# A cross-attention and FP4 feed-forward layer: context loaded in quarters ahead of x, V's bias added on evacuation, and a new order on every engine

**Trace summary.** How to read it: one execution, slowest core, us unless ns; L and a number is a source line. 1 busy time by engine, 2 the same in 40 slices (tenths; PEclk the granted TensorE clock), 3 DMA queues, 4 the chain that set the end, 5 groups by cost and what they waited for, 6 DMA issues and landing times.

```text
span 146.6 us, 3288 instructions; the slowest of 8 cores (143.0 to 146.6 us)
## 1 busy us (share of the span) xinstructions
PE 123.4 (84%) x1271; PEld 70.3 (48%) x1271; DVE 106.4 (73%) x273; ACT 98.1 (67%) x142; POOL 13.3 (9%) x36
## 2 busy tenths in 40 slices
PE   0089999995994999879979899999999949999980
PEld 0055574543562555444545445454466524546750
DVE  1336778649868097299998737899895899999940
ACT  2104658888976969959999999999980038454320
POOL 3300000000200000000394003000000410000000
PEclk9999999999999689999999999999999999999996
DMA  3980899993375004134700000000000100000021
GB/s 86 226 302 23 183 271 259 286 311 102 79 159 158 7 16 93 38 72 96 255 16 0 0 4 0 0 7 0 4 0 0 36 2 0 0 0 7 0 74 51
DMA packets 6965, 11.81 MB, mean 81 GB/s; under 512 B 1056, under 2 KB 3360, under 8 KB 6944
## 3 DMA queue, kind: packets, MB, share of 16 engines
q1 hardware_dynamic: 6368, 10.62, 27.0%
q10 hardware_dynamic: 576, 0.92, 2.2%
HBM read 7.34 MB, written 0.52 MB: 54 GB/s over the span
## 4 chain that ended last, share of the span: by engine, by line
PE 35%; DVE 23%; DMA 14%; SPq 13%; issue 5%; ACT 5%; POOL 2%; DVEq 0%; ACTq 0%; POOLq 0%
PE score L1325 13%; PE bankM L1325 11%; PE o_ps L1325 8%; SPq L357 7%; DMA wd_raw<-w_down 7%; ACT prob L514 4%; DMA mask_in<-mask 3%; SPq L348 3%; DMA xres<-x 3%; SPq L339 3%; DVE wgu_raw L741 2%; DVE qsc L731 1%; DMA ql<-tql 1%; DVE hid L741 1%; DVE hid L742 1%
## 5 line engine op out<-in xcount | busy, mean ns | idle before, releaser
L514 ACT ACTIVATE prob<-score,bsh 128x1024 f32<-128x1024 f32 x64 | 67.9, 1119 | 3.4 <-PE score L1325 3.1
L1325 PE MATMUL o_ps<-prob,v_aug 128*17 128x256 f32 x512 | 33.7, 385 | 0.1
L1325 PE MATMUL score<-qh,kS 32*128 32x256 f32 x256 | 20.6, 332 | 3.5 <-ACT prob L514 3.3
L1325 PEld LDWEIGHTS score<-qh,kS 32*128 32x128 f32 x256 | 12.7, 186 | 17.7 <-ACT prob L514 12.4
L1325 PEld LDWEIGHTS o_ps<-prob,v_aug 128*17 128x17 f32 x512 | 12.8, 97 | 11.0 <-issue 1.8
L1325 PE MATMUL score<-ql,kS 32*128 32x256 f32 x256 | 17.0, 277 | 0.0
L1325 PEld LDWEIGHTS score<-ql,kS 32*128 32x128 f32 x256 | 12.8, 187 | 0.0
L1325 PE MATMUL bankM<-wguT,xqT 128*128 128x512 f32 (+1 forms) x24 | 10.9, 578 | 1.5 <-DVE hid L949 1.5
L1325 PE MATMUL score<-wguT,xqT 128*128 128x512 f32 (+1 forms) x20 | 8.7, 575 | 0.6 <-ACT xqT L262 0.6
L446 POOL TENSOR_TENSOR xres<-xres,bop 128x256 f32<-128x256 f32 x4 | 5.3, 1357 | 32.5 <-DVE bop L893 32.5
L550 ACT ACTIVATE hid<-bankM 128x256 f32<-128x256 f32 (+1 forms) x6 | 2.2, 367 | 9.1 <-PE bankM L1325 9.1
(11 more groups left out here) (171 smaller groups left out, 219.1 us busy)
## 6 DMA issues: line engine op xcount, KB each, us to landing
mask_in<-mask SPq DMA_DIRECT2D x4, 512.0 KB, 5.5
wgu_raw<-w_gate_up SPq DMA_DIRECT2D x4, 352.0 KB, 5.7
kS<-th SPq DMA_DIRECT2D x8, 128.0 KB, 3.5
kS<-tl SPq DMA_DIRECT2D x8, 128.0 KB, 3.8
wd_raw<-w_down SPq DMA_DIRECT2D x2, 384.0 KB, 9.4
qh<-tqh SPq DMA_DIRECT2D x12, 64.0 KB, 2.0
ql<-tql SPq DMA_DIRECT2D x12, 64.0 KB, 2.0
wq<-w_q SPq DMA_DIRECT2D x2, 257.0 KB, 6.5
```

Source lines behind the costliest of these rows:

```text
L514: nc.scalar.activation(prob[:, t % NPROB, 2 * p:2 * p + 2, :], score[:, u:u + 2, :], ACT.Exp, scale=SCALE, bias=bsh[:, hf, m, 2 * a + p:2 ...
L1325: return nc.tensor.matmul(out, lhsT, rhs, start=start, stop=stop, skip_group_check=shared)
```

**Starting point.**

| | us |
|---|---|
| median of 3 runs | 148.82 (148.72 to 159.38) |
| profiled execution, its own time | 148.41 |
| its span, slowest core (all: 143.0 to 146.6) | 146.6 |
| TensorE busy | 123.4 (84%) |
| VectorE busy | 106.4 (73%) |
| ScalarE busy | 98.1 (67%) |

**Task.**

```python
def xattn(query, ctx, w_q, b_q, w_k, b_k, w_v, b_v, w_o, b_o):
    q, k, v = (heads(a @ w.T + b) for a, w, b in ((query, w_q, b_q), (ctx, w_k, b_k), (ctx, w_v, b_v)))
    p = softmax(where(mask == 0, -1e9, q @ k.T / sqrt(16)))
    return merged(p @ v) @ w_o.T + b_o

def fp4_linear(x, w):                 # both rounded to E2M1 in blocks of 16
    return fp4_quant_dequant(x) @ fp4_quant_dequant(w).T

x = x + xattn(layernorm(x), ctx, ...)
xn = layernorm(x)
h = silu(fp4_linear(xn, w_gate)) * fp4_linear(xn, w_up)
x = x + fp4_linear(h, w_down)
```

**Change tried.** The two halves of ctx are loaded as four quarters, two of them ahead of x in SyncE's queue, and the first K projection is made in quarters and comes before the transposes of x. `w_v` carries V's bias beside it, and VectorE adds it while it empties V's bank; the `bo` product, `value_bias` and `bias_row` are gone, and GpSimd adds `b_o` alone to the residual. For tiles 2 and 3 the residual was added by TensorE (a product with the identity) and the sum copied by ScalarE; now VectorE adds it while it empties the bank, as for tiles 0 and 1. The lists of all engines are in another order. Cut to its core:

```diff
+            def load_ctx(u):
+                load(cT[:, u // 2, 0, 256 * (u % 2):256 * (u % 2) + 256], io["ctx"][u // 2, 0][:, 256 * (u % 2):256 * (u % 2) + 256], ctx_loaded[u][0])
+
+            for u in range(2):
+                load_ctx(u)
             load(xres[:, 0:2, :].rearrange("p t d -> p (t d)"), io["x"][0], x_loaded[0])
-            load(cT[:, 0, 0, :], io["ctx"][0, 0], ctx_loaded[0][0])
-            load(cT[:, 1, 0, :], io["ctx"][1, 0], ctx_loaded[1][0])
+            for u in range(2, 4):
+                load_ctx(u)
...
 # GpSimd
-            evacuated(pool, ("bo",))
+            pool.wait_ge(wo_loaded, 16)
             for t in range(TT):
-                nc.gpsimd.tensor_tensor(xres[:, t, :], xres[:, t, :], bop[:], ALU.add).then_inc(xb_ready, 1)
+                nc.gpsimd.tensor_tensor(xres[:, t, :], xres[:, t, :], wo[:, MT * D:], ALU.add).then_inc(xb_ready, 1)
...
 # ScalarE
-            for half in range(2):
-                load(cT[:, half, 1, :], io["ctx"][half, 1], ctx_loaded[half][1])
+            for u in range(4):
+                load(cT[:, u // 2, 1, 256 * (u % 2):256 * (u % 2) + 256], io["ctx"][u // 2, 1][:, 256 * (u % 2):256 * (u % 2) + 256], ctx_loaded[u][1])
...
-            def value_bias():
...
-            def keep_x2(t):
-                act.wait_ge(x2_centred, t + 1)
-                nc.scalar.copy(x2[:, t, :], filled(act, ("op", t))[:, 0:D]).then_inc(tail_free["op"], 1)
...
+            k0_high_of(eng, 0)
+            k0_square(1)
+            k0_high_of(eng, 1)
+            keep_xt0(eng, 1)
             k0_square(0)
-            k0_square(1)
-            q0_high_of(eng, 0)
-            k0_high_of(eng, 1)
-            keep_v(eng, 3)
-            q0_square(0)
             q0_high_of(eng, 1)
             q0_square(1)
-            keep_v(eng, 2)
-            w_magn(0)
+            q0_high_of(eng, 0)
+            q0_square(0)
             exp(0, 0)
             exp(0, 1)
+            k1_high_of(eng, 0)
             k1_square(0)
             exp(1, 0)
             exp(1, 1)
+            w_magn(0)
...
             exp(7, 1)
-            look(0)
+            w_magn(2)
             exp(8, 0)
             exp(8, 1)
             exp(9, 0)
-            w_magn(2)
             exp(9, 1)
+            look(0)
             exp(10, 0)
+            look(1)
...
 # VectorE
+            def keep_v(kt):
...
+                nc.vector.tensor_tensor(v_aug[:, kt, :, 0:DK], bank[:, 0:D].rearrange("p (h e) -> p h e", e=DK),
+                                        wv[:, DC * D:].rearrange("p (h e) -> p h e", e=DK), ALU.add).then_inc(v0_kept[kt] if kt < 2 else beside_free, 1)
...
             def project(t):
-                filled(dve, ("op", t))
+                bank = filled(dve, ("op", t))
                 dve.wait_ge(xb_ready, t + 1)
-                nc.vector.tensor_tensor(x2[:, t, :], bankM[:, 0:D], xres[:, t, :], ALU.add).then_inc(beside_free, 1)
+                nc.vector.tensor_tensor(x2[:, t, :], bank[:, 0:D], xres[:, t, :], ALU.add).then_inc(free_of(("op", t)), 1)
...
             scaled(0)
-            keep_xt0(eng, 1)
+            k0_rest_of(0)
             keep_xt0(eng, 0)
-            k0_high_of(eng, 0)
-            k0_rest_of(0)
+            k0_rest_of(1)
+            keep_v(3)
+            peak(("nk", 0, 1))
             weight(0, 0)
-            k0_rest_of(1)
...
             o_turn_back(1, 1)
+            keep_turned(eng, 0, 1)
+            project(2)
+            stats2(2)
+            project(3)
+            moments2(2)
+            stats2(3)
+            centred(2)
...
 # TensorE
+            def first_k(h, quarter):
+                if h == 0 and quarter == 0:
                     pe.wait_ge(wk_loaded[0], 16)
-                project_k(score[:, 4 + h, :], 0, h).then_inc(k0_filled[h], 1)
+                for c in range(DC):
+                    pe.wait_ge(ctx_loaded[2 * h + quarter][c], 16)
+                ins = project_k(score[:, 4 + h, :], 0, h, 256 * quarter, 256 * quarter + 256)
+                if quarter == 1:
+                    ins.then_inc(k0_filled[h], 1)
...
-                elif kind == "bo":
...
             def first_projection(t):
                 bank = tail_taken(("op", t))
-                pe.wait_ge(xb_ready, TT)
-                mm(bank[:, 0:D], ident[:], xres[:, t, :], True, False)
                 pe.wait_ge(o_norm, 3)
-                op_part(bank, t, 0, False, False)
+                op_part(bank, t, 0, True, False)
...
+            first_k(0, 0)
+            first_k(0, 1)
+            first_k(1, 0)
+            first_k(1, 1)
             first_x_turned()
-            first_k(0)
-            first_k(1)
-            first_q(0)
+            first_k_norms()
             beside("v", 3)
             first_q(1)
+            first_q(0)
             beside("nk", 0, 0)
+            first_v(1)
+            beside("nq", 0, 0)
             first_v(0)
-            beside("nq", 0, 0)
-            first_k_norms()
             beside("v", 2)
-            first_v(1)
+            qk(0)
             beside("bc", 0, 0)
-            qk(0)
...
+            pv(30)
+            pv(31)
             beside("th", 0, 0)
-            pv(30)
             first_projection(2)
+            first_projection(3)
             beside("th", 0, 1)
-            pv(31)
+            tail("op", 2)
+            tail("op", 3)
             beside("dn", 0)
-            tail("op", 2)
-            first_projection(3)
-            tail("op", 3)
             beside("gu", 1, 1)
+            tail("tq", 2)
             beside("gu", 1, 2)
```

More of the change, by code:

```diff
@@ L135, in build @@
         x_loaded = [sem(f"x_loaded{u}") for u in range(HF)]
-        ctx_loaded = [[sem(f"ctx_loaded{u}{c}") for c in range(DC)] for u in range(2)]
+        ctx_loaded = [[sem(f"ctx_loaded{u}{c}") for c in range(DC)] for u in range(4)]
         wk_loaded = [sem(f"w_k_loaded{m}") for m in range(MT)]
@@ L188, in evacuated @@
             else:
-                eng.wait_ge(tail_free[use[0]], tail_rank(use))
+                if use in turned_kept:
+                    eng.wait_ge(turned_kept[use], 1)
+                else:
+                    eng.wait_ge(tail_free[use[0]], tail_rank(use))
         def filled(eng, use):
@@ L629, in _ @@
             exp(23, 0)
+            w_magn(4)
             exp(23, 1)
+            exp(24, 0)
             gate(0, 0)
-            exp(24, 0)
-            w_magn(4)
             exp(24, 1)
+            w_magn(5)
             exp(25, 0)
+            exp(25, 1)
             gate(0, 1)
+            exp(26, 0)
             x_magn(1)
-            exp(25, 1)
-            exp(26, 0)
             exp(26, 1)
-            gate(0, 2)
             exp(27, 0)
             exp(27, 1)
-            h_magn(0, 0)
+            gate(0, 2)
             exp(28, 0)
-            w_magn(5)
             exp(28, 1)
@@ L649, in _ @@
             exp(29, 1)
-            gate(1, 0)
+            exp(30, 0)
+            h_magn(0, 0)
             h_magn(0, 1)
-            exp(30, 0)
             exp(30, 1)
             exp(31, 0)
+            exp(31, 1)
+            gate(1, 0)
             keep_turned(eng, 0, 0)
-            exp(31, 1)
-            keep_turned(eng, 0, 1)
+            x_magn(2)
+            x_magn(3)
             gate(1, 1)
-            x_magn(2)
+            keep_xq(eng, 2)
             gate(1, 2)
-            keep_xq(eng, 2)
-            x_magn(3)
+            h_magn(1, 0)
             nc.scalar.activation(primed[:], ones[:], ACT.Silu)
-            h_magn(1, 0)
             gate(2, 0)
-            keep_x2(2)
-            keep_x2(3)
             gate(2, 1)
@@ L671, in _ @@
             gate(2, 2)
+            keep_turned(eng, 1, 0)
             h_magn(2, 0)
+            gate(3, 0)
             h_magn(2, 1)
-            keep_turned(eng, 1, 0)
-            gate(3, 0)
+            keep_turned(eng, 1, 1)
             gate(3, 1)
-            keep_turned(eng, 1, 1)
             h_magn(2, 2)
             gate(3, 2)
+            h_magn(3, 0)
             keep_turned(eng, 2, 0)
-            h_magn(3, 0)
             keep_turned(eng, 2, 1)
@@ L978, in _ @@
+            keep_v(2)
             weight(0, 2)
-            peak(("nq", 0, 0))
-            peak(("nk", 0, 1))
+            shifts(0, 0)
             q0_rest_of(1)
-            bounded(0, 0)
-            diagonal(0, 0)
+            weight(1, 0)
             weight(0, 3)
[L985 to L989, removed]
+            weight(1, 1)
             k1_rest_of(0)
+            stats(1)
+            keep_v(7)
@@ L1005, in _ @@
[L1005 to L1008, removed]
+            weight(2, 2)
+            weight(3, 1)
+            weight(1, 3)
+            keep_v(4)
             moments(1)
-            keep_v(eng, 5)
-            weight(1, 3)
+            weight(0, 5)
+            keep_v(5)
+            scaled(1)
             peak(("nq", 1, 0))
             peak(("nk", 1, 1))
+            weight(2, 3)
             bounded(1, 0)
             diagonal(1, 0)
+            keep_v(6)
@@ L1016, in _ @@
```

(135 more changed lines are left out.)

216 lines of the change are left out of this document (83 added, 133 removed), and 6 rows, old and new, of the table BESIDE.

**Predicted.** The prediction took small steps to bound the start, then TensorE and ScalarE, TensorE almost without a gap from about 82 us, and VectorE with TensorE last. Gains 3 + 1 + 1.5 = 5.5 us gave 148.8 to 143.3 us, range 140.2 to 146.8.

**Outcome.** The kernel now needs 3.7% less time.

| | before | after |
|---|---|---|
| median, us | 148.77 | 142.97 (141.47 to 143.32) |
| ratio, 95% interval | | 0.963 (0.9558 to 0.9702) |
| span of the slowest core, profiled execution | 146.6 | 141.5 |
| mean of the eight cores' spans | 144.9 | 138.6 |

The account below looks back on a forecast made before the run.

Parts of the forecast that it names:

- The start: Up to the first exponential: ctx quarters ahead of x, K's projection ahead of x's transposes; first exponential at about 18 us, 3 us gained.
- the queries' chain: In the start: transposes, Q, norms and bound still follow x, which lands a little later, but find TensorE free; no separate size.
- The middle: Exponentials' stage: looking at the mask later removes up to 2 us of ScalarE's wait, 1 us counted as other waits come next.
- the mask's wait: In the middle: the mask's transfer, 4.97 us, ends a wait of ScalarE on the chain; later reading removes up to 2 us.
- The end: Last tiles: TensorE loses bias and residual products, tile 0's down projection no longer stands ahead, VectorE adds more; net 1.5 us gained.
- The rival: First gate product: VectorE finishes the weights' rounding late, TensorE waits, head start gone, 152 us; chance of slower 0.05.

**Why the prediction was right in its time and wrong in its terms.**

- **Main cause.** The kernel went from 148.8 to 143.0 us because the new order of ScalarE's, VectorE's and TensorE's lists between sets 2 and 31 lets ScalarE run its 64 exponentials almost without a wait. With the old order put back there alone, and every load, the start, the arithmetic and the tail as changed, the kernel took 148.5 us, 0.997 of before where the change gave 0.963. The stage of the exponentials took 85.8 us before, 79.9 after and 84.2 in that run, and ScalarE's idle time in it 6.6, 1.8 and 5.2 us. That the order alone would give the gain in the kernel before isn't shown. The old arithmetic put back alone cost 1.0 us by the ratio and 2.2 us by the mean of the cores' spans, the old start put back alone 0.8 and 1.7 us.
- **What bounds the kernel.** The prediction had TensorE and ScalarE share the pace, and TensorE alone from 82 us on. This step was wrong: ScalarE needs at least the 78 us of its own load for the stage, and all it waits for adds to that. After the change it is busy for 19.30 of 19.30 us in sets 16 to 23 of core 1, while TensorE has 1.9 us idle there. In the last sets both are full, and there 1.2 us of ScalarE's load moved behind the last exponential, where it isn't the limit: sets 28 to 31 went from 10.6 to 8.9 us.
- **The start: 3 us predicted, 0.7 us measured.** The mechanism was half right. The prediction had K's projection begin at 5 to 5.5 us and K's spread (the DMAs that write it to other partitions) at 9.5 to 10 us. As a mean of the cores they began at 5.3 and 11.2 us, the spread 2.6 us sooner than before. Two steps failed. The first is how long the projection takes: it ran at half pace. Its first four passes took 2.05 us, as four such passes take in a stretch with a granted clock of half (2.08 us), against 1.13 us at full clock. On the slowest core all 16 passes went so, and with 1.4 us of waiting for the second quarter of ctx they lasted until 14.06 us. The second is that the queries' chain "finds TensorE free": on that core x was normalised by 10.5 us, but TensorE, whose order is fixed, turned it only behind K, at 13.85 us; as a mean of the cores at 12.1 us where it had been 7.9 us. x itself landed 2.6 us later as a mean. The old start put back cost 1.0 us at the first exponential and 1.3 us more in sets 0 to 3, of which two cores' loss of clock makes 0.7; over all profiled kernels with the one or the other start the first exponential differs by 0.5 us.
- **The middle: 1 us predicted, 5.9 us measured** (sets 28 to 31 included). The term was mis-sized most here. Only the mask's wait was priced, and it is the wrong unit: with the mask's readings alone moved in the kernel before, the time was 0.991 of before, 1.3 us. Of the 5.9 us, 4.2 went with the old order put back; the rest is of the other edits and of differences between executions. What was not read from the trace is that a delay travels: Q's second half, its spread, the norm and VectorE's list are one chain across four engines.
- **The end: 1.5 us predicted, 0.4 us lost.** TensorE lost the bias product and the residual products, as said. But the bias product ran at 70 us, in the stage that ScalarE paces, and not at the end, and the stretch behind the last exponential took 37.7 instead of 37.3 us, with work moved into it. Moving the down projection of tile 0 behind the output projections was counted as a gain; with the old order and the new arithmetic it fills TensorE's wait for the last head outputs, and moved on its own it left 2.14 us idle there and an end of 40.6 instead of 40.1 us. The new arithmetic in the new order is worth 1.0 us (143.95 without it, which is within the intervals); in the old order it made the kernel slower, 151.8 us, as all eight cores lost their clock in the tail, which took 40.1 us.
- **The sum** was right by errors that cancel: 3 + 1 + 1.5 = 5.5 us predicted, 0.7 + 5.9 - 0.4 = 6.2 us measured on the mean of the cores.
- **TensorE's clock**, which the prediction left out, is a part of it. Before, four of eight cores fell to 1.2 GHz once in the stage and took 86.5 us for it, the others 85.1; after, none fell. Core 0 of before fell after 2.03 us of idleness at 45 to 47 us; core 1 was idle for 2.04 us there, behind the same wait of ScalarE for the mask, and didn't fall. Cores 2 and 4 fell at 37 us, shortly behind stretches of 1.09 and 1.41 us. The Trainium skill's page "TensorE: Matmul & The Clock Gate", section "What's actually happening", says that the clock is granted by recent activity and that the observation runs freely of the kernel; the traces agree, as the same idle stretch costs some cores the clock and others not. The length of one stretch doesn't decide it: with the middle's old order put back, four cores fell behind a stretch of 1.27 us, and one kept its clock behind 3.06 us.
- **The rival** (weights finished late, 152 us) didn't come about: the first gate product of the changed kernel isn't waited for.
- **The loads.** That ctx ahead of x delays x, although half of it goes through another engine's queue, agrees with the Trainium skill, "DMA: Bandwidth & Descriptors", section "Issuing engines are not separate DMA queues": x was issued 0.9 us later and landed at 7.2 instead of 4.7 us as a mean of the cores; with the old loads put back it landed at 4.3 us.
- **Left open** is how the 4.2 us of the middle's order divide over its parts. Three calls of ScalarE moved back cost 7 us, and the second half's old order alone cost 6.2 us, each more than the whole old order (5.6 us, or 5.1 by the ratios). Each opened a new wait of 2.8 to 6.2 us, and all cores lost the clock; how much is the wait's and how much the clock's isn't separated.

**What to carry to other kernels.**

Where one engine has a load close to the length of a stage, count its idle time in that stage on every core, and judge a reordering by what it does to this sum; moving one wait pays little when the next is close behind. Filler work (a weight's rounding, a mask's reading) must never stand ahead of a link that another engine waits for, and its own inputs must be early: in lists of fixed order a weight's step that came 7 us late, 3 us of it by a wait for the mask, came back as a 6 us wait of VectorE and one of 4 us of ScalarE. Before removing or moving TensorE work, look at what waits the work was covering: in these runs idle stretches of 1.1 to 3.6 us were followed by half clock, on some cores or on all.

**What was not expected of the hardware.**

- TensorE fell to 1.2 GHz behind idle stretches of 2.03, 2.14, 2.49, 2.80 and 3.56 us, and with the middle's old order behind one of only 1.27 us, on four of eight cores. Behind the 1.46 us that the tail of the kernel before has, no core lost the clock, and one core kept it behind 3.06 us. The length of the last idle stretch alone doesn't tell.
- The same program loses the clock on some cores and not on others, and this spreads the cores: in the kernel before the slowest two (0 and 7, 146.6 and 146.5 us) are two of the four with a drop.
- The first products ran at half pace, although the granted clock is shown as full from the start. The first four K passes of the changed kernel on core 0 (256 columns of float32 each) took 2.05 us, and four passes of the same shape at full clock 1.13 us. In the kernel before, core 0 has such a group in the stretch at 48 to 52 us, whose granted clock is half:

```profile
49.46 2.08 PE L1325 MATMUL bankM<-xT,wq 128*128 128x256 f32 x4
```

  On core 0 all 16 K passes of the changed kernel took at least 0.63 us each; on core 1 those from the eighth on took 0.38 to 0.46 us. The kernel before pays this too, on the transposes and the first three or so of its eight K passes (512 columns, 1.06 us each, later 0.59). So what came first on an idle TensorE ran at half pace, and the change put K's projection there. What the start would be with other work first wasn't tried.
